# Gate values of z stored by partition and fetched four items at a time; y kept in the used columns of x

### What is the reference?

```python
xz = xn @ W_in.T + b_in
x_proj, z = jnp.split(xz, 2, axis=-1)
z = silu(z)
...
y = x_mean @ W_C.T + D_skip * x_proj      # x_mean: a long convolution of x_proj @ W_B.T
y = y * z
y = y @ W_out.T + b_out
return y + residual
# then x = x + layernorm(...), and the second layer: two ternary-weight linears
# (1024 -> 4096 -> 1024) with a depthwise convolution between them
```

### What does the change do?

`s_sz` holds a row of 8 x 2050 values for each partition, not 1024 rows of 2050. One load brings four items (128 partitions x 4 x 256 values) into one of three four-item slots, 16 loads in all. At tile t SyncE issues the load for tile t+2's items, before the store of tile t-1; it waits for the gate product that last read the slot. For units 1 to 6, y's halves are written over the columns of `f_xh` and `f_xl` that the unit before used; units 0 and 7 keep a buffer. The waits of y's writers on the W_out products of two units before are gone, save for unit 7. The split of b_out moves into the first stage. The space that this frees holds the larger `b_gz`.

```diff
 WU = 256
 WV = WU + 2
 NIT = NU * KD
+
+NGZ = 3
+NHALF = 2 * NU
 AT_SQ = {2 + p: NOWN + p for p in range(12)}
 AT_RUN = {3 + p: NOWN + p for p in range(12)}
...
     d_out = DT("out", [TOWN, D], F32, "ExternalOutput")
     s_logat = nc.dram_tensor("s_logat", [S, D], F32).ap()
-    s_sz = nc.dram_tensor("s_sz", [D, TLOC], F32).ap()
+    s_sz = nc.dram_tensor("s_sz", [128, KD * TLOC], F32).ap()
     s_x2 = nc.dram_tensor("s_x2", [TLOC, D], F32).ap()
     s_xq = nc.dram_tensor("s_xq", [D, TLOC], F16).ap()
     s_wq = nc.dram_tensor("s_wq", [128, NCK * 2048], F8).ap()
...
     sb_bo2 = at("b_bo2", [33, 2 * D], BF16, 2 * D * 2)
     sb_wq8 = at("b_wq8", [128, 2 * 1024], F8, 2 * 1024)
     place[0] = max(place[0], small)
-    sb_gz = at("b_gz", [128, 4 * WV], F32, 4 * WV * 4)
+    sb_y = at("b_y", [128, 3 * WV], F32, 3 * WV * 4)
     sb_q = at("b_q", [128, 3 * D], F16, 3 * D * 2)
     sb_wca = at("b_wca", [128, 1024], F32, 4096)
     assert place[0] <= keep
...
     sb_wol = at("b_wol", [128, KD * D], BF16, KD * D * 2)
     assert place[0] <= zone4
     place[0] = zone4
-    sb_yh = at("b_yh", [128, 2 * KD * WV], BF16, 2 * KD * WV * 2)
-    sb_yl = at("b_yl", [128, 2 * KD * WV], BF16, 2 * KD * WV * 2)
-    sb_y = at("b_y", [128, 3 * WV], F32, 3 * WV * 4)
+    sb_gz = at("b_gz", [128, NGZ * 4 * WV], F32, NGZ * 4 * WV * 4)
+    sb_yh = at("b_yh", [128, KD * WV], BF16, KD * WV * 2)
+    sb_yl = at("b_yl", [128, KD * WV], BF16, KD * WV * 2)
     sb_xqs = at("b_xqs", [128, KD * WU], F16, KD * WU * 2)
     sb_wcb = at("b_wcb", [128, 1024], F32, 4096)
+    assert place[0] <= 229376
     place[0] = base
     sb_ev = at("b_ev", [128, 3 * WX], F32, 3 * WX * 4)
...
     Q_A, Q_T, XM_T, XM_V = sig("q_scalar"), sig("q_tensor"), sig("xmean_tensor"), sig("xmean_vector")
     XMST, XMLD, SH_T, SH_V = sig("xmean_stored"), sig("xmean_loaded"), sig("shift_tensor"), sig("shift_vector")
     BOLD, WO_V = sig("bout_loaded"), sig("bout_vector")
-    GZLD, XNLD = [sig(f"gate_z_loaded{k}") for k in range(4)], [sig("xown_loaded0"), sig("xown_loaded1")]
+    GZLD, XNLD = [sig(f"gate_z_loaded{k}") for k in range(NGZ)], [sig("xown_loaded0"), sig("xown_loaded1")]
     GT_T, GT_V, GT_A = sig("gate_tensor"), sig("gate_vector"), sig("gate_scalar")
     LN_T, LN_V, LN_A, LN_G = sig("ln_tensor"), sig("ln_vector"), sig("ln_scalar"), sig("ln_gpsimd")
     X2ST, XQST = [sig("x2_stored0"), sig("x2_stored1")], sig("xq_stored")
...
         return sb_y.ap()[:, (q % 3) * WV:(q % 3) * WV + n]
     def gz_slot(q, n):
-        return sb_gz.ap()[:, (q % 4) * WV:(q % 4) * WV + n]
-
-    def y_at(h, q):
+        o = (q // 4 % NGZ * 4 + q % 4) * WV
+        return sb_gz.ap()[:, o:o + n]
+
+    def apart(u):
+
+        return u == 0 or u == NU - 1
+
+    def y_at(part, q):
         u, mo = divmod(q, KD)
-        o = (u % 2) * KD * WV + mo * WV
-        return h.ap()[:, o:o + unit_cols(u)]
+        if apart(u):
+            return (sb_yh, sb_yl)[part].ap()[:, mo * WV:mo * WV + unit_cols(u)]
+        o = mo * TLOC + (u - 1) * WU
+        return (sb_xh, sb_xl)[part].ap()[:, o:o + WU]
+
+    def y_rows(part, t, k, h):
+
+        u = unit_of(t)
+        if apart(u):
+            o = k * WV + t * 128 - u * WU
+            return (sb_yh, sb_yl)[part].ap()[:, o:o + h]
+        o = k * TLOC + t * 128 - WU
+        return (sb_xh, sb_xl)[part].ap()[:, o:o + h]
     def item_bank(q):
         return ps[(4, 5, 7)[q % 3]]
...
                 if LAST[j - 3] == i:
                     s_wr(e, j)
             e.wait_ge(*WI_A.at("out", i))
-            e.dma_start(out=capd(s_sz, mi * 128 * TLOC + n * TC, [[TLOC, 128], [1, TC]]),
+            e.dma_start(out=capd(s_sz, mi * TLOC + n * TC, [[KD * TLOC, 128], [1, TC]]),
                         in_=sb_o.ap()[:, (i % 3) * TC:(i % 3) * TC + TC]).then_inc(*XZ[i % 3].dma(i))
             if i + 1 in AT_P:
                 for s in AT_P[i + 1]:
...
                 e.wait_ge(*XMST.end())
                 for g in range(5):
                     e.dma_start(out=sb_xm32.ap()[16 * g:16 * g + 16, :], in_=s_xm).then_inc(*XMLD.dma())
-        for q in range(4):
-            s_gz(e, q)
-        for q in range(4, KD):
-            s_gz(e, q)
+        for f in range(NGZ):
+            s_gz(e, f)
         e.wait_ge(*WS_V.at(23))
         for t in range(2):
             s_xown(e, t)
         for t in range(NT + 3):
-            items = items_of(t) if t < NT else range(0)
-            for q in items[:3]:
-                s_gz(e, q)
+            for f in (NGZ, NGZ + 1) if t == 0 else (t + NGZ + 1,):
+                if f < NHALF:
+                    s_gz(e, f)
             if 1 <= t <= NT:
                 h = tile_rows(t - 1)
                 e.wait_ge(*LN_V.at("x2", t - 1))
...
                             in_=sb_y4.ap()[0:h, ((t - 1) % 2) * D:((t - 1) % 2) * D + D]).then_inc(*X2ST[(t - 1) % 2].dma(t - 1))
                 if t + 1 < NT:
                     s_xown(e, t + 1)
-            for q in items[3:]:
-                s_gz(e, q)
             if t == 14:
-                e.wait_ge(*GT_T.at("item", NIT - 1))
+                e.wait_ge(*GT_T.at("mm", 13))
                 for k in range(2):
                     e.wait_ge(*WQST[k].end())
             if t == 15:
...
             e.wait_ge(*WS_V.at(j - 2))
         e.dma_start(out=wr_of(j), in_=d_win[8 + j]).then_inc(*WRLD[j % 2].dma(j))
-    def s_gz(e, q):
-        u, mo = divmod(q, KD)
-        if q > 3:
-            e.wait_ge(*GT_V.at("gate", q - 4))
-        elif q == 0:
+    def s_gz(e, f):
+
+        u, half = divmod(f, 2)
+        if f >= NGZ:
+            e.wait_ge(*GT_V.at("gate", 4 * (f - NGZ) + 3))
+        elif f == 0:
             for k in range(3):
                 e.wait_ge(*XZ[k].end())
             e.wait_ge(*ST_V.at("xm"))
+            e.wait_ge(*WO_V.end())
         n = unit_cols(u)
-        e.dma_start(out=gz_slot(q, n), in_=capd(s_sz, mo * 128 * TLOC + u * WU, [[TLOC, 128], [1, n]])
-                    ).then_inc(*GZLD[q % 4].dma(q))
+        e.dma_start(out=caps(sb_gz, f % NGZ * 4 * WV, [[NGZ * 4 * WV, 128], [WV, 4], [1, n]]),
+                    in_=capd(s_sz, half * 4 * TLOC + u * WU, [[KD * TLOC, 128], [TLOC, 4], [1, n]])
+                    ).then_inc(*GZLD[f % NGZ].dma(f))
     def s_xown(e, t):
         h = tile_rows(t)
...
             e.wait_ge(*GT_V.at("lo", u * KD + KD - 1))
             if t > 1:
                 e.wait_ge(*LN_V.at("y4", t - 2))
-            o = (u % 2) * KD * WV + t * 128 - u * WU
             for half in range(2):
                 out = ps[(t % 2) * 2 + half][0:h, :]
                 e.matmul(out, sb_on.ap()[:, 0:h], sb_bo2.ap()[:, half * 512:half * 512 + 512], start=True, stop=False
                          ).then_inc(*GT_T.up())
                 for pi in range(3):
-                    y, wo = (sb_yl if pi == 2 else sb_yh).ap(), (sb_wol if pi == 1 else sb_woh).ap()
+                    wo = (sb_wol if pi == 1 else sb_woh).ap()
                     for k in range(KD):
-                        e.matmul(out, y[:, o + k * WV:o + k * WV + h], wo[:, k * D + half * 512:k * D + half * 512 + 512],
+                        e.matmul(out, y_rows(pi // 2, t, k, h), wo[:, k * D + half * 512:k * D + half * 512 + 512],
                                  start=False, stop=pi == 2 and k == KD - 1).then_inc(*GT_T.up("mm", t))
             if t > 1:
                 t_xqt(e, t - 2)
...
                 for q in range(4):
                     e.tensor_copy(sb_xmt.ap()[:, q * NQ:q * NQ + NQ], qbank(q * 4)[:, 0:NQ]).then_inc(*XM_V.up())
             if i == AT_TOEP + 2:
+                v_bout(e)
                 v_xmstack(e)
             if i in SPLIT_AT:
                 for j in SPLIT_AT[i]:
...
                         v_wmul(e, j)
                 for j in SPLIT_AT[i]:
                     v_wlo(e, j)
-        v_bout(e)
         for q in range(KD):
             v_gate(e, q)
             if q:
...
     def v_gate(e, q):
         u, mo = divmod(q, KD)
         n = unit_cols(u)
-        e.wait_ge(*GZLD[q % 4].at(q))
+        e.wait_ge(*GZLD[q // 4 % NGZ].at(q // 4))
         if q > 2:
             e.wait_ge(*GT_V.at("lo", q - 3))
         e.wait_ge(*GT_T.at("item", q))
...
     def v_gatelo(e, q):
         u = q // KD
-        if u > 1:
-            e.wait_ge(*GT_T.at("mm", 2 * u - 3))
+        if u == NU - 1:
+            e.wait_ge(*GT_T.at("mm", 1))
         e.wait_ge(*GT_A.at("hi", q))
-        e.tensor_tensor(y_at(sb_yl, q), y_slot(q, unit_cols(u)), y_at(sb_yh, q), op=ALU.subtract
+        e.tensor_tensor(y_at(1, q), y_slot(q, unit_cols(u)), y_at(0, q), op=ALU.subtract
                         ).then_inc(*GT_V.up("lo", q))
     def ev_of(w, mh):
...
     def a_gatehi(e, q):
         u = q // KD
-        if u > 1:
-            e.wait_ge(*GT_T.at("mm", 2 * u - 3))
+        if u == NU - 1:
+            e.wait_ge(*GT_T.at("mm", 1))
         e.wait_ge(*GT_V.at("gate", q))
-        e.activation(y_at(sb_yh, q), y_slot(q, unit_cols(u)), AF.Copy).then_inc(*GT_A.up("hi", q))
```

(1 more changed line is left out.)

### What does the profiler show before the change?

The page is one execution under the profiler, slowest core; times in us unless marked ns, Lnnn a source line. Parts: engine busy times, 40 slices in busy tenths (PEclk is TensorE's granted clock), DMA queues, the critical chain, the costliest instruction groups (busy, mean ns, idle before and its releaser), DMA issues.

```text
span 1627.4 us, 23415 instructions; the slowest of 8 cores (1584.6 to 1627.4 us)
## 1 busy us (share of the span) xinstructions
PE 1278.5 (79%) x8148; PEld 789.7 (49%) x8148; DVE 888.2 (55%) x1449; ACT 829.8 (51%) x1118; POOL 94.9 (6%) x165
## 2 busy tenths in 40 slices
PE   2685899789985987866888966553698898888977
PEld 1272445565444754543655623442575566466433
DVE  1177402432045435443443444798798889889842
ACT  1334544668971323332343443786666677577531
POOL 0000000000010111111100010000000000000000
PEclk9767899798997997988999987898799999999989
DMA  9544566787365364556544575543001101110011
GB/s 274 190 155 134 188 230 215 216 244 195 97 165 141 88 170 137 117 162 128 122 137 152 169 189 177 154 155 117 1 1 53 66 14 29 50 52 27 27 65 65
DMA packets 86961, 206.31 MB, mean 127 GB/s; under 512 B 8471, under 2 KB 50759, under 8 KB 82668
## 3 DMA queue, kind: packets, MB, share of 16 engines
q0 software_dynamic: 26224, 113.78, 22.8%
q1 hardware_dynamic: 60620, 91.02, 20.7%
HBM read 170.99 MB, written 33.79 MB: 126 GB/s over the span
## 4 chain that ended last, share of the span: by engine, by line
PE 43%; DMA 17%; DVE 15%; issue 11%; ACT 11%; SPq 3%; DVEq 0%; ACTq 0%; POOLq 0%
PE psum L902 12%; PE psum L743 9%; PE psum L866 9%; DMA b_gz<-s_sz 7%; DMA f_wr<-w_in_t 4%; PE psum L653 3%; PE psum L700 3%; DMA f_xr<-x_rev_t 2%; DMA b_wca<-w_t 2%; DVE b_h L1364 2%; PE psum L803 2%; PE psum L775 1%; DVE f_xt L1229 1%; DVE b_ev L1309 1%; DVE f_xl L1236 1%
## 5 line engine op out<-in xcount | busy, mean ns | idle before, releaser
L866 PE MATMUL psum<-b_xq,b_w1q 128*128 128x257 f16 x2048 | 256.6, 279 | 91.0 <-DVE b_ev L1309 79.1
L866 PEld LDWEIGHTS psum<-b_xq,b_w1q 128*128 128x128 fp8e4 x2048 | 199.0, 100 | 158.5 <-issue 118.4
L902 PE MATMUL psum<-b_w2q,b_hq 128*128 128x512 fp8e4 x1024 | 242.1, 385 | 12.3 <-DVE b_x2t L1400 12.3
L902 PEld LDWEIGHTS psum<-b_w2q,b_hq 128*128 128x128 f16 x1024 | 101.4, 99 | 117.5 <-issue 19.7
L1275 DVE SCALAR_TENSOR_TENSOR b_y<-psum,c_dsb,b_gz 128x256 f32<-128x256 f32 (+1 forms) x64 | 30.8, 482 | 181.1 <-DMA b_gz<-s_sz 96.2
L1635 ACT ACTIVATE b_hs<-b_hs,c_cw 128x512 f32<-128x512 f32 x128 | 92.0, 719 | 57.1 <-DVE b_hs L1324 57.1
L1593 ACT ACTIVATE b_yh<-b_y 128x256 bf16<-128x256 f32 (+1 forms) x64 | 26.2, 410 | 163.0 <-DVE b_y L1275 155.4
L1321 DVE SCALAR_TENSOR_TENSOR b_hs<-b_ev,c_cw,b_hs 128x512 f32<-128x512 f32 x128 | 95.1, 743 | 18.3 <-ACT b_hs L1629 18.2
L1324 DVE SCALAR_TENSOR_TENSOR b_hs<-b_ev,c_cw,b_hs 128x512 f32<-128x512 f32 x128 | 96.1, 751 | 14.4 <-DVE b_hs L1321 1.4
L743 PE MATMUL psum<-f_xh,b_wxh 128*128 128x256 bf16 (+1 forms) x512 | 75.4, 295 | 22.4 <-DVE b_y L1275 22.4
L1629 ACT ACTIVATE b_hs<-b_ev,c_cw 128x512 f32<-128x512 f32 x128 | 90.1, 707 | 4.7 <-DVE b_ev L1309 4.7
(11 more groups left out here) (225 smaller groups left out, 2067.8 us busy)
## 6 DMA issues: line engine op xcount, KB each, us to landing
f_xr<-x_rev_t POOLq DMA_DIRECT2D x15, 2048.0 KB, 10.7
f_pk<-w_t POOLq DMA_DIRECT2D x16, 1024.0 KB, 7.8
b_wca<-w_t POOLq DMA_DIRECT2D x32, 512.0 KB, 4.9
b_wcb<-w_t POOLq DMA_DIRECT2D x32, 512.0 KB, 7.0
b_wck<-w_t POOLq DMA_DIRECT2D x16, 1024.0 KB, 5.2
f_xt<-xo_t SPq DMA_DIRECT2D x5, 1640.0 KB, 9.2
s_sz<-f_o SPq DMA_DIRECT2D x40, 205.0 KB, 5.1
f_lab<-s_logat SPq DMA_DIRECT2D x16, 512.0 KB, 6.7
```

Of the source, the lines that this page charges most:

```text
L866: e.matmul(psum[:, o:o + 257], sb_w1q.ap()[:, k * DH + mh * 128:k * DH + mh * 128 + 128], x[:, c:c + 257], start=k == 0, stop=k == KD - 1) ...
L902: e.matmul(ps[4 + (t % 2) * 2 + half], sb_hq[i].ap()[:, kh * 128:kh * 128 + 128], sb_w2q.ap()[:, kh * D + half * 512:kh * D + half * 512 + ...
```

### How long did it take before?

| | before |
|---|---|
| time, median of 3 runs | 1638.82 us (1601.61 to 1669.86) |
| span of the profiled execution, slowest core (core 5) | 1627.4 us |
| spans of the 8 cores in it | 1584.6 to 1627.4 us |
| PE busy / DVE busy / ACT busy | 1278.5 / 888.2 / 829.8 us |
| 560 to 940 us of core 5: PE busy, granted clock | 309.06 us of 380.00, 0.91 |
| the same: DVE busy, ACT busy | 165.88 us, 135.26 us |
| `b_gz` loads: count, issue to landing | 64; 2.5 / 8.0 / 13.0 us (least, median, most) |

### Did it help?

Change in run time: -4.0%.

| | before | after |
|---|---|---|
| time, median | 1620.21 us (4 runs, 1599.94 to 1669.86) | 1532.05 us (4 runs, 1527.98 to 1552.26) |
| ratio to before | | 0.960 (95% interval 0.951 to 0.969): faster |
| span of the profiled execution, core 5, the slowest | 1627.4 us | 1533.4 us |
| spans of the 8 cores in it | 1584.6 to 1627.4 us | 1503.6 to 1533.4 us |
| first item to last W_out product, median of the cores | 469 us (461 to 508) | 407 us (401 to 420) |

The lower half of the table comes from the first and last starts of four lines' matmuls on each core, in each kernel's profiled execution. 62 us of the difference lie in the token stage and 14 us in the stage ahead of it; nothing lies behind them.

A forecast was written before the change was run, and what follows sets the result against it. In the token stage no engine was full; a once-per-tile ring of waits through the late fourth gate load bound it. From 1627 us, 95 off at most, about 28 and some 5 given back, 62 net: 1565 us, range 1528 to 1612.

The forecast's parts named there:

- The load is in the ring that sets the tile's length, and goes out of it: Token stage: the fourth gate load, 9.41 us to land, closes the ring each tile; issued two tiles ahead, it leaves.
- the ring: Token stage, once per tile: residual-sum store, fourth gate load (9.41 us), gate product, ScalarE's rounding, bank emptying, TensorE waiting.
- The first item behind each stop costs 2.2 us more: TensorE's first item after a stop takes 4.79 us, the next 2.62; about 2.2 us in 11 tiles, 24 us.
- 95 us at most by waits and clock: Token stage, most to gain: PE's own idle time of 71 us plus 24 us of slow first items.
- Weight loads waited for by VectorE give 28 us back, slower cores and larger loads 5 us: Shorter tiles give back 3 to 4 us each at two-slot weight loads; slower cores' other stages and larger loads, some 5.
- 62 us off 1627 us: Whole kernel: net gain left from 95 us after about 28 us and some 5 us given back.
- the 33 us given back: Token stage and slower cores: about 28 us at weight loads, some 5 us by other stages and larger loads.
- The bank is what TensorE stands still for, through ScalarE's order: Token stage: TensorE waits 59.9 us in 11 tiles for the transpose bank, emptied behind ScalarE's rounding after the late load.
- y over x and the moved bias split bring next to nothing: y's writes over x and the move of the bias split were said to cost and bring next to nothing.
- The strongest other side: Two-slot weight loads with fixed-order conversions need nearly the whole 31 us tile; time stays about 1620 us; within 2%: 0.14.

### Why was the prediction right, and by how much it was off?

The main cause of the measured gain is that the tile's fourth load of gate values no longer waits in SyncE's queue behind the store of the last tile's residual sum. With that order alone changed in the kernel before, the time fell to 0.970 of it (1537.39 us); with the late single loads put back into the kernel after, it rose to 0.993 (1584.19 us). The whole change gave 0.960 (1532.05 us).

- "The load is in the ring that sets the tile's length, and goes out of it": right. TensorE's wait for the transpose bank fell from 59.9 to 10.7 us on the profiled core, for gate products from 22.4 to 6.2 us, and the load left the chain of waits. (11.4 of the 22.4 us were one wait at the start of the stage, which is no part of the ring; it is the 6.2 us that are left.)
- "The first item behind each stop costs 2.2 us more": right. In a stop and through most of the first item behind it the granted clock was 0.50; with the stops gone it is 1.00 from 560 to 760 us of core 2, where it was 0.93.
- "95 us at most by waits and clock": right for the core it was read from. Core 5's stretch from first item to last W_out product went from 508 to 420 us, 88 us. But this was the worst core of a long execution: the median core's stretch was 469 us and lost 62 us.
- "Weight loads waited for by VectorE give 28 us back, slower cores and larger loads 5 us": this is the term that was mis-sized. VectorE's waits for weights did rise, from 17.0 to 48.4 us on core 5, but nearly all of it lies under TensorE's 22.6 us of matmuls a tile. 10.0 us reached TensorE on core 5 and 6.1 us on core 4, in three tiles together, and at most 1 us a tile on the other six cores. Larger loads cost nothing: with one-item loads ahead of the store the kernel took 1525.83 us. A wait of VectorE was priced as if it were one of TensorE.
- "62 us off 1627 us": that the typical core's stretch lost just 62 us is luck. The 95 us were read from the worst core and are 33 us too much for the typical one, and the 33 us given back hardly came. Nothing was forecast for the stage ahead of the items, which ended 14 us sooner in the profiled execution. The starting point was the span of a long execution; 24 later ones of the kernel before had medians of 1603.04 and 1593.38 us. Hence 1565 us was 33 us too much, though in the range.
- "The bank is what TensorE stands still for, through ScalarE's order": right, but half the story. With ScalarE emptying the bank ahead of the late item, and the load as late as before, the kernel took 0.989 of before, and TensorE still waited 26 to 34 us for the bank (before 50 to 74). By its trace VectorE's stop also came to the bank, by way of late weight loads and a late normalization; no run tested that way alone.
- "y over x and the moved bias split bring next to nothing", and of the layout nothing was said: roughly right. With one-item loads ahead of the store these three together are worth about 1% (1537.39 us without, 1525.83 with them): 3 us in the token stage, 8 us ahead of it. The 8 us come back when the layout alone is put back, though executions of one layout differ by as much. The 3 us are about what TensorE waits less for its first gate product once the bias split stands no longer ahead of it (4.6 to 6.2 us over the cores, for 7.3 to 10.4). That leaves nothing clear of noise for y over x; neither of the two was run alone.

The strongest other side, that weight loads in two slots need the whole of the old 31 us tile, was wrong: they keep up with tiles of 22.6 us.

### What carries over to other kernels?

A load in a queue of fixed order is as late as the slowest thing ahead of it: before buying buffers or larger transfers, ask which wait stands in front of the load, and move the load ahead of it; here one moved load per tile gave three quarters of the gain. A wait on an engine off the critical path is to be priced by what passes its slack, not by its length. And read the sum from a median core as well as from the slowest one of the one execution at hand.

### What did the runs show of the hardware?

The same store of 128 rows of 1640 bytes landed sooner when the rows lay 65,600 bytes apart in DRAM (each partition's own stretch) than when they lay 8,200 bytes apart: medians by core of 3.4 to 4.8 us in four kernels against 4.6 to 6.9 us in four kernels. Two kernels that differ in nothing but the layout have 3.7 to 4.5 us and 5.3 to 6.1 us, in one execution each. Why was not tried: the starts of the rows also differ in alignment (65,600 is a multiple of 64, 8,200 is not).
